# State-space stage: residual add on TensorE, write-back and moments on ScalarE, three of eight products on GpSimd

### What is the reference?

```python
# layer 0: x = x + mamba(layer_norm(group_norm(x)))
xin, z = split(xn @ W_in.T)                      # 256 channels each
u = silu(causal_conv4(xin) + conv_b)
dt, Bm, Cm = split(u @ W_xproj.T, [8, 16, 16])
delta = softplus(dt @ W_dt.T + b_dt)
def step(h, ...):                                # 256 channels x 16 states
    h = exp(delta * A) * h + (delta * u) * B_t
    y = einsum('bdn,bn->bd', h, C_t)
y = (y + u * D) * silu(z)
out = y @ W_out.T
# layer 1: x = x + spatially varying 3x3 convolution(group_norm(x))
```

### Which lines change?

The projection's accumulation in `mid_ps[1]` now starts with a matmul of the identity with the old rows of `x`, so that the bank holds the new rows. ScalarE copies them back (`keep_sum`), with their sum over the tile as a second output, and three steps later squares their distance from the group mean of the first norm, with the sum of the squares as a second output (`keep_squares`; its elementwise output goes into the buffer `sq`). VectorE's add and its statistics of the tile are gone from this stage; a chain of five small VectorE operations (`moments`) makes the mean and variance once at the end. Unit 7 of the odd tiles moves from GpSimd to VectorE. The step of "stats" goes from 13 to 15.

```diff
-    "skip0": -1, "skip1": 3, "gate0": 6, "gate1": 10, "project": 12, "stats": 13,
+    "skip0": -1, "skip1": 3, "gate0": 6, "gate1": 10, "project": 12, "stats": 15,
...
 def on_pool(q):
-    t, k = divmod(q, UNITS)
-    return k in (1, 3, 5) or (k == 7 and t % 2 == 1)
+    return q % UNITS in (1, 3, 5)
...
+        neg_mean, neg_dmean, totals = cols[:, 56:57], cols[:, 57:58], cols[:, 58:60]
+        tile_sums = sb("tile_sums", [C, 2, TILES])
...   TensorE, step "project"
                     pe.wait_ge(S["gate_done"], HALVES * (t + 1))
                     pe.wait_ge(S["delta_ready"], min(t + 3, TILES))
+                    mm(mid_ps[1][:, :], ident, px(t), stop=False)
                     for h in range(HALVES):
-                        m = mm(mid_ps[1][:, :], w_out[:, h, :], zs[t % ZS_BUFS][:, h, :], start=(h == 0), stop=(h == 1))
+                        m = mm(mid_ps[1][:, :], w_out[:, h, :], zs[t % ZS_BUFS][:, h, :], start=False, stop=(h == 1))
                     m.then_inc(S["proj_ready"], 1)
...   ScalarE, after the decay n of a step
+                t = tile_at(w, "project")
+                if t is not None and n == 2:
+                    keep_sum(t)
+                t = tile_at(w, "stats")
+                if t is not None and n == 2:
+                    keep_squares(t)
...
+            def keep_sum(t):
+                act.wait_ge(S["proj_ready"], t + 1)
+                act.activation(px(t), mid_ps[1][:, :], ACT.Copy,
+                               accum_out=tile_sums[:, 0, t:t + 1]).then_inc(S["x0_upd"], 1)
+
+            def keep_squares(t):
+                act.wait_ge(S["x0_upd"], t + 1)
+                act.wait_ge(S["neg_ready"], 1)
+                act.wait_ge(S["xn_ready"], min(t + 4, TILES))
+                act.activation(sq, px(t), ACT.Square, bias=neg_mean,
+                               accum_out=tile_sums[:, 1, t:t + 1]).then_inc(S["stats_done"], 1)
...   VectorE
+            def moments():
+                done = S["totals_ready"]
+                dve.tensor_reduce(totals, tile_sums[:, :, :], mybir.AxisListType.X, ALU.add).then_inc(done, 1)
+                dve.wait_ge(done, 1)
+                dve.tensor_scalar(mv, totals, 1.0 / (H * W), None, ALU.mult).then_inc(done, 1)
+                dve.wait_ge(done, 2)
+                dve.tensor_tensor(dmean, mv[:, 0:1], neg_mean, ALU.add).then_inc(done, 1)
+                dve.wait_ge(done, 3)
+                dve.tensor_scalar(neg_dmean, dmean, -1.0, None, ALU.mult).then_inc(done, 1)
+                dve.wait_ge(done, 4)
+                dve.scalar_tensor_tensor(out=mv[:, 1:2], in0=dmean, scalar=neg_dmean, in1=mv[:, 1:2], op0=ALU.mult,
+                                         op1=ALU.add).then_inc(S["mv_ready"], 1)
...   group_norm(layer)
-                dve.bn_aggr(mv, stats[:, :, :].rearrange("p t s -> p (t s)")).then_inc(S["mv_ready"], 1)
+                if layer == 1:
+                    moments()
+                else:
+                    dve.bn_aggr(mv, stats[:, :, :].rearrange("p t s -> p (t s)")).then_inc(S["mv_ready"], 1)
...
             group_norm(0)
+            dve.tensor_scalar(neg_mean, gmean, -1.0, None, ALU.mult).then_inc(S["neg_ready"], 1)
...   VectorE's steps
-                t = tile_at(w, "project")
-                if t is not None:
-                    dve.wait_ge(S["proj_ready"], t + 1)
-                    dve.tensor_tensor(px(t), mid_ps[1][:, :], px(t), ALU.add).then_inc(S["x0_upd"], 1)
-                t = tile_at(w, "stats")
-                if t is not None:
-                    dve.wait_ge(S["x0_upd"], t + 1)
-                    tile_stats(t)
```

More of the change, by code:

```diff
@@ L297, in build @@
         names = """weights_in kernels_in late_in prep_pool prep_dve prep_pe prep_act
-            stats_done mv_ready gmean_ps gmean_ready gvar_ready gvar_ps glog_ready grstd_ready
+            stats_done neg_ready totals_ready mv_ready gmean_ps gmean_ready gvar_ready gvar_ps glog_ready grstd_ready
             gshift_ready g_ready cen_ready sq_ready var_ready lnv_ready rs_ready hist_done xn_ready
```

### What does the profiler show before the change?

The page is one execution under the profiler, slowest core; times in us unless marked ns, Lnnn a source line. Parts: engine busy times, 40 slices in busy tenths (PEclk is TensorE's granted clock), DMA queues, the critical chain, the costliest instruction groups (busy, mean ns, idle before and its releaser), DMA issues.

```text
span 2562.9 us, 23590 instructions; the slowest of 8 cores (2554.9 to 2562.9 us)
## 1 busy us (share of the span) xinstructions
PE 1836.2 (72%) x6866; PEld 807.1 (31%) x6866; DVE 2266.9 (88%) x2341; ACT 1362.6 (53%) x2179; POOL 2183.1 (85%) x700
## 2 busy tenths in 40 slices
PE   2666677666767667667776666776568999788788
PEld 1211222221222212212222211222124554688577
DVE  3499999999999999999999999999969999799578
ACT  0566666666666666665666656666422222444422
POOL 1499999999999999999999999999949899565056
PEclk9788778788788877878887887878679999899789
DMA  5566666566666656666665666665510000000101
GB/s 154 91 108 112 103 118 102 91 95 108 110 114 109 98 90 100 113 104 116 106 95 92 109 109 103 118 100 94 98 46 1 1 1 1 1 1 1 34 21 46
DMA packets 123248, 205.72 MB, mean 80 GB/s; under 512 B 23792, under 2 KB 28912, under 8 KB 121968
## 3 DMA queue, kind: packets, MB, share of 16 engines
q1 hardware_dynamic: 120288, 202.72, 46.7%
q10 hardware_dynamic: 2832, 1.49, 0.3%
HBM read 13.29 MB, written 4.19 MB: 7 GB/s over the span
## 4 chain that ended last, share of the span: by engine, by line
POOL 37%; PE 21%; issue 15%; DVE 11%; DMA 7%; SPq 5%; ACT 3%; ACTq 1%; POOLq 0%; DVEq 0%
PE bank L419 21%; POOL arena L991 14%; POOL arena L981 12%; DMA arena<-arena 6%; POOL over L1000 5%; SPq L360 4%; DVE v_part L1270 3%; POOL arena L972 3%; POOL over L1003 3%; DVE arena L1128 1%; POOL over L1006 1%; DVE arena L1280 1%; DVE stats L1050 1%; DVE xres L1289 1%; ACTq L696 1%
## 5 line engine op out<-in xcount | busy, mean ns | idle before, releaser
L1128 DVE TENSOR_TENSOR_SCAN arena<-bank,state,arena 128x512 f32<-128x512 f32 x1024 | 1227.5, 1263 | 133.8 <-ACT bank L726 65.5
L981 POOL TENSOR_TENSOR arena<-arena 128x2048 f32<-128x2048 f32 x256 | 1155.2, 4539 | 33.5 <-DMA arena<-arena 33.5
L726 ACT ACTIVATE bank<-arena,a_neg 128x512 f32<-128x512 f32 x1024 | 703.6, 691 | 608.9 <-DVE arena L1128 603.8
L419 PE MATMUL bank<-arena,w_c 128*128 128x512 f32 x704 | 404.1, 710 | 194.9 <-DVE arena L1144 193.0
L991 POOL TENSOR_TENSOR arena<-arena 128x2048 f32<-128x2048 f32 x112 | 506.0, 4518 | 42.1 <-ACT state L715 42.1
L419 PE MATMUL bank<-arena,sum_sel 128*32 128x512 f32 x2048 | 350.2, 781 | 167.1 <-DVE arena L1136 127.4
L1136 DVE TENSOR_TENSOR arena<-arena,bank 128x2048 f32<-128x2048 f32 x144 | 325.8, 2263 | 0.0
L419 PEld LDWEIGHTS bank<-arena,w_c 128*128 128x128 f32 x704 | 158.6, 231 | 395.4 <-DVE arena L1144 221.3
L419 PE MATMUL bank<-v_part,w_hl 128*128 128x256 f32 x1728 | 229.1, 293 | 36.3 <-DVE v_part L1270 33.8
L419 PEld LDWEIGHTS bank<-v_part,w_hl 128*128 128x128 f32 x1728 | 219.5, 200 | 52.0 <-DVE v_part L1270 41.8
L1237 DVE TENSOR_TENSOR over<-bank,arena 128x512 f32<-128x512 f32 x288 | 185.5, 683 | 11.7 <-PE bank L419 10.5
(11 more groups left out here) (137 smaller groups left out, 2255.4 us busy)
## 6 DMA issues: line engine op xcount, KB each, us to landing
arena<-arena SPq DMA_DIRECT2D x512, 256.0 KB, 4.6
arena<-arena SPq DMA_DIRECT2D x768, 64.0 KB, 3.9
xres<-in_x SPq DMA_DIRECT2D x8, 1024.0 KB, 11.8
out<-arena SPq DMA_DIRECT2D x16, 256.0 KB, 2.0
arena<-over SPq DMA_DIRECT2D x32, 64.0 KB
arena<-in_w SPq DMA_DIRECT2D x2, 576.0 KB, 5.1
arena<-in_t_rot SPq DMA_DIRECT2D x1, 1024.0 KB, 5.9
arena<-in_conv_rows ACTq DMA_DIRECT2D x1, 512.0 KB
```

The lines of the kernel that those rows point to most:

```text
L419: return pe.matmul(dst, lhs, rhs, start=start, stop=stop)
L726: act.activation(da_ps[i % DA_BANKS][:, :], delta_rep[h][:, d, :], ACT.Exp, scale=a_neg[:, QUADS * k + d:QUADS * k + d + 1]).then_inc(S["d ...
L981: pool.tensor_tensor(chain[q % X_BUFS], du_rep[h], b_sb[g].unsqueeze(1).broadcast_to([C, QUADS, T]), ALU.mult).then_inc(S["drive_ready"], 1)
L1128: dve.tensor_tensor_scan(x, da_ps[i % DA_BANKS][:, :], x, state[:, QUADS * k + d:QUADS * k + d + 1], ALU.mult, ALU.add).then_inc(S["scan_r ...
```

### What were the times without the change?

| | |
|---|---|
| time, median of 3 runs | 2565.14 us (2564.21 to 2565.32) |
| time of the profiled execution | 2564.66 us |
| its span on the slowest core | 2562.9 us |
| VectorE busy, whole span | 2266.9 us (88%) |
| GpSimd busy, whole span | 2183.1 us (85%) |
| TensorE busy, whole span | 1836.2 us (72%) |
| ScalarE busy, whole span | 1362.6 us (53%) |
| from 700 to 1300 us: GpSimd, VectorE, TensorE, ScalarE busy | 577.80, 559.72, 410.28, 380.85 of 600 us |

### Faster or slower?

The edit saved 1.3% of the run time.

The changed kernel takes 2531.09 and 2532.22 us, against 2564.21 to 2565.32 us before: 0.9869 of the time before, 95% interval 0.9846 to 0.9892, so 34 us less (28 to 40).

What follows compares the result with a forecast made beforehand. GpSimd paced the state-space tiles at 56.1 us; afterwards VectorE would, at 52.2 + 2.0 + about 0.4 = 54.6. Gaining 48 us over 32 tiles, less 1 or 2 once, gave 2518 us, 8 times in 10 between 2492 and 2548.

Steps and rivals of the forecast that it cites:

- The mechanism that was forecast: State-space stage before the change: GpSimd sets the pace, busy 54.2 of 56.1 us a tile.
- The base pace: State-space stage before the change: two tiles take 112.28 us, so one takes 56.1 us.
- The new pace: State-space stage after the change: 54.6 us a tile, a gain of 1.5 us a tile, 48 us over 32 tiles.
- a sum that does not hold: VectorE, per tile: own work 52.2 us, plus 2.0 waiting for ScalarE, plus about 0.4 waiting for drives: 54.6.
- GpSimd, with 2 us to spare: GpSimd, per tile: work falls 2.26 to 51.9 us, leaving 2 us spare; about 0.4 us of drive waits stay.
- The chain of five small operations: Replaces the aggregation: costs 1 or 2 us once.
- The slower case: State-space tiles: ScalarE's passes delay decays, adding 1.3 us; 57.2 us a tile, kernel about 2600 us; slower chance 0.08.

### Why was the prediction right in direction and range, and too large in the gain?

It forecast 2518 us, from a gain of 48 us in the tiles less 1 or 2 us once; the kernel takes 2531 to 2532 us, a gain of 34.

**The main cause: GpSimd no longer has twelve long operations in any tile.** With only the choice of units changed, and VectorE's add and statistics kept, the kernel ran at the pace of the full change, 54.6 us a tile, and took 2529.27 us in one execution and 2539.84 in another. With only the adds and the moments moved it ran at 55.46 us a tile and took 0.9986 of the time before, interval 0.9951 to 1.0021; seven of the nine executions behind that took 2554.05 to 2559.11 us, about 8 us less than before. The mechanism that was forecast, GpSimd setting the pace before, held in the tiles with twelve. This is its timeline in the kernel before, from the product of unit 1 (first row) to that of the next tile (last row), over a tile whose unit 7 was GpSimd's (the row at 995.63):

```profile
952.96 4.51 POOL L991 TENSOR_TENSOR arena<-arena 128x2048 f32<-128x2048 f32 x1 [3.66 <-ACT state L715]
957.43 9.01 POOL L981 TENSOR_TENSOR arena<-arena 128x2048 f32<-128x2048 f32 x2
966.40 4.52 POOL L991 TENSOR_TENSOR arena<-arena 128x2048 f32<-128x2048 f32 x1
970.89 2.34 POOL L972 TENSOR_TENSOR arena<-arena 128x1024 f32<-128x1024 f32 x1
973.19 9.02 POOL L981 TENSOR_TENSOR arena<-arena 128x2048 f32<-128x2048 f32 x2
982.18 4.50 POOL L991 TENSOR_TENSOR arena<-arena 128x2048 f32<-128x2048 f32 x1
986.64 9.02 POOL L981 TENSOR_TENSOR arena<-arena 128x2048 f32<-128x2048 f32 x2
995.63 4.51 POOL L991 TENSOR_TENSOR arena<-arena 128x2048 f32<-128x2048 f32 x1
1000.11 9.01 POOL L981 TENSOR_TENSOR arena<-arena 128x2048 f32<-128x2048 f32 x2
1009.09 4.50 POOL L991 TENSOR_TENSOR arena<-arena 128x2048 f32<-128x2048 f32 x1
```

There is no gap from 952.96 to 1009.09, 56.13 us: in such a tile nothing but GpSimd's length counts. In the tiles between, with eleven long operations, GpSimd waits (3.66 us at the top). From GpSimd's product of unit 1 to that of the next tile, tiles with twelve took 56.1 us, those between 54.6 to 56.1, on average 55.4; after the change both kinds take 54.6. So of the 2.2 us gained on a pair of tiles, two thirds came from the first kind and a third from the second.

**The base pace was mis-sized; this is where the missing gain went.** The prediction took 56.1 us a tile from one pair of tiles, 112.28 us. Over 28 tiles the pace before was 55.75. The new pace of 54.6 was forecast and measured, so the gain is 1.13 us a tile and not 1.5; 0.4 us over 32 tiles is 12 of the 14 us that are missing. From the sums that make delta in one tile to those two tiles on, pairs of tiles took 110.7 to 112.2 us; the pair that the prediction read was one of the long ones.

**The new pace came out right, by luck, from a sum that does not hold.** The prediction said that the pace passes to VectorE: 52.2 us of its own work, 2.0 of waiting for ScalarE's decays, and about 0.4 left of its waits for GpSimd's drives. In the changed kernel it waits 1.26 us a tile for ScalarE and 1.5 for drives, which leaves 51.8 of its own. And the pace is not VectorE's: kept on VectorE, the add and the statistics, about 1.2 us a tile, left it at 54.6, while the sum would have gone to about 55.8. GpSimd, with 2 us to spare, was to be out of the way; it is not. The pace is that of a ring through both engines, with ScalarE and TensorE between: a chain of operations, each started by the one before, that leads from an operation of one tile to the same operation of the next. First GpSimd in the changed kernel, from the product of unit 1 to that of the next tile:

```profile
884.00 4.51 POOL L1011 TENSOR_TENSOR arena<-arena 128x2048 f32<-128x2048 f32 x1 [2.18 <-ACT state L717]
888.47 9.02 POOL L1001 TENSOR_TENSOR arena<-arena 128x2048 f32<-128x2048 f32 x2
897.45 4.52 POOL L1011 TENSOR_TENSOR arena<-arena 128x2048 f32<-128x2048 f32 x1
901.92 2.35 POOL L992 TENSOR_TENSOR arena<-arena 128x1024 f32<-128x1024 f32 x1
904.22 9.02 POOL L1001 TENSOR_TENSOR arena<-arena 128x2048 f32<-128x2048 f32 x2
913.19 4.52 POOL L1011 TENSOR_TENSOR arena<-arena 128x2048 f32<-128x2048 f32 x1
917.66 13.55 POOL L1001 TENSOR_TENSOR arena<-arena 128x2048 f32<-128x2048 f32 x3
932.01 4.54 POOL L1001 TENSOR_TENSOR arena<-arena 128x2048 f32<-128x2048 f32 x1 [0.80 <-DMA arena<-arena]
938.53 4.51 POOL L1011 TENSOR_TENSOR arena<-arena 128x2048 f32<-128x2048 f32 x1 [1.98 <-ACT state L717]
```

and VectorE over the end of the same tile:

```profile
922.29 4.81 DVE L1165 TENSOR_TENSOR_SCAN arena<-bank,state,arena 128x512 f32<-128x512 f32 x4 [0.54 <-issue]
...
936.19 10.68 DVE L1165 TENSOR_TENSOR_SCAN arena<-bank,state,arena 128x512 f32<-128x512 f32 x9 [1.20 <-ACT bank L728]
```

GpSimd begins the product of unit 1 at 884.00, when ScalarE has saved that unit's state (a copy of the last column of its scans, made before the product overwrites them), and runs without a gap into the three drives that start at 917.66. The first of them ends 4.5 us later, at 922.2, and VectorE's scans of the next tile's first unit start at 922.29. They lead, past ScalarE's gates (silu passes, from 928.2 to 935.5 us, with a wait of 1.93 us for TensorE in them) and the decays behind these, to the scan that starts at 936.19; its unit is saved, and GpSimd starts the next product of unit 1 at 938.53. GpSimd's part is 38.3 us and the rest 16.2: 54.5 in all. Three cuts or additions outside this ring changed nothing. The add and the statistics are in VectorE's part of the tile in which it waits for drives; a drive cut to half just ahead of GpSimd's wait left the time at 2531.00 us; ScalarE's squares cut from 706 to 281 ns left it at 2531.44. The same half drive cut inside GpSimd's unbroken run brought 2509.17 us, 53.86 us a tile.

**The chain of five small operations was to cost 1 or 2 us; it costs no more than the aggregation that it replaced.** From its first operation to the copy of the group mean it takes 1.7 us, from 1856.31 to 1857.97; the aggregation took 1.8, from 1888.32 to 1890.14.

**The slower case, decays delayed by ScalarE's added passes, did not come.** VectorE's wait for ScalarE went down, from 39.3 us in 19 waits to 25.1 in 20 between 400 and 1500 us, and it did not react when ScalarE squared only 4 of the 512 positions of a tile (25.4 us).

**TensorE's clock is not the cause in the tiles with twelve; in those between it has a part.** The mean granted clock from 240 to 1740 us rose from 0.80 to 0.84. It was 0.84 as well with only the adds and the moments moved, at 55.46 us a tile, and 0.83 with only the product moved, at the new pace, so the mean does not decide. But the clock shows why the tiles between took from 54.6 to 56.1 us before. GpSimd's part of the ring is the same 38.2 us in them, and the rest takes 16.4, 17.4 or 17.9. In that rest ScalarE's gates wait for TensorE, whose run of work up to them begins with eight matmuls (with `w_c`) after a pause. These are their rows in a tile of 56.04 us (from 896.92) and in one of 54.57 (from 1009.09) in the kernel before:

```profile
930.15 6.73 PE L419 MATMUL bank<-arena,w_c 128*128 128x512 f32 x8 [6.47 <-DVE arena L1144]
...
1042.31 5.27 PE L419 MATMUL bank<-arena,w_c 128*128 128x512 f32 x8 [6.23 <-DVE arena L1144]
```

The mean granted clock over the first was 0.54, so nearly all of it lay at the lower of the two levels (1.2 GHz); over the second it was 0.70. ScalarE's gates then waited 3.5 us for TensorE in the first and 2.1 in the second. The eight matmuls differ by 1.46 us and the rests of the ring by 1.48. In the changed kernel the eight take 5.7 to 5.9 us in every tile and the rest 16.3 to 16.7.

The 8 us that the adds and the moments gained alone lie here too. With VectorE's statistics gone from ahead of the operation that releases the eight matmuls, these began 0.6 us earlier against GpSimd's drive, and in the tiles between the rest fell to 16.3 to 16.9 us. With only the product moved they still began 0.6 us later than in the changed kernel, but took 5.3 us at a clock of 0.69 where they take 5.9 at 0.63, and ended at the same place.

**What stays open.** What makes the granted clock rise later in some tiles than in others; no run isolates it. The part of the clock in the tiles between is read from the trace and not tested by a run either.

### What carries over to other kernels?

When two engines feed each other, each with its operations in a fixed order, add up the ring before the busy times: follow one unbroken run of one engine to the operation that it releases on the other, and from there back to the wait that opens the run. Shortening an operation can pay only inside that ring, and no further than to the next wait: the same 2.2 us a tile was worth 22 us in all inside it and nothing outside. And take the pace of a stage over all its tiles, since a split that alternates between tiles can make one pair differ from the mean by a third of the gain that one is trying to forecast (here 0.4 of 1.13 us a tile).

### What did the runs show of the hardware that was not expected?

- In all 32 tiles, each of ScalarE's two passes with a sum as second output is followed by an instruction of its own that reads the sum, 0.19 us on the engine (ACTIVATION_READ_ACCUMULATOR, 191 ns after the copy and 186 after the square). The copy itself takes 577 ns, the square 706.
- GpSimd's products took 4518 ns before and 4516 after, VectorE's read-outs 2263 and 2259, though one of eight changed engine in every other tile. The Trainium skill (SBUF — State Buffer, section "SBUF: two separate sides") says that a VectorE operation with two inputs in that memory (SBUF, the cores' on-chip memory) and a GpSimd operation that reads it shut each other out for a whole instruction. The read-out takes one of its inputs from a matmul's bank, so by that page nothing would change; the trace agrees in that neither got slower.
